# Driving three of sixteen states of a selective scan on TensorE and ScalarE instead of VectorE

## The chip, the cores and the metric

The kernel runs on one core of a Trainium2 chip. A core has five engines with instruction streams of their own: PE (TensorE, the matrix engine), DVE (VectorE), ACT (ScalarE), POOL (GpSimd), and SP (SyncE), which here only issues DMAs. They work on SBUF and on PSUM, the memory that PE writes; POOL works on SBUF tiles alone. Engines wait for one another by semaphores, and each runs its instructions in the written order. The metric is the time of one execution in microseconds (us).

## The reference

Three stages follow one another: a bidirectional selective scan ("Mamba") over four images of 64 channels and 1024 tokens, causal attention, and a bank of spectral filters. The change touches the first. For each batch entry and each of two directions:

```python
xz = x @ W_in
xp, z = (xz[..., :D_INNER], xz[..., D_INNER:])
...
xc = jax.nn.silu(xprev * conv_w[:, 0] + xp * conv_w[:, 1] + conv_b)
xdb = xc @ W_x
...
dt = jax.nn.softplus(dt_r @ W_dt + b_dt)
A = -jnp.exp(A_log)
def step(h, inp):
    dt_t, B_t, C_t, x_t = inp
    dA = jnp.exp(dt_t[:, :, None] * A)
    h = dA * h + (dt_t * x_t)[:, :, None] * B_t[:, None, :]
    y = jnp.einsum('bds,bs->bd', h, C_t)
    return (h, y)
...
y = jnp.moveaxis(ys, 0, 1) + D * xc
y = y * jax.nn.silu(z)
return y @ W_out
```

D_INNER is 128 channels, there are 16 states, and the two directions are added, normalised over groups and added to x.

## The kernel before

The scan stage has 8 units (4 batch entries, directions f and b in turn), and in a unit 16 states s. All big tiles are 128 channels by 1024 tokens in fp32. For each state three things are made and used:

- the **decay** exp(dt * A[s]), by ACT into one of three SBUF tiles `decay` (`decay_of`), or into PSUM for a shared state (`shared_decay_of`);
- the **drive** (dt * x) * B[s]. B[s] is one row that a DMA spreads over 128 partitions into one of four tiles `b_wide`. For most states DVE multiplies it with dt*x in PSUM (`ps_x`) into the one PSUM tile `ps_d` (`drive_step`, L874). For the five shared states 2, 3, 6, 9, 15 POOL does it in SBUF (`share`, L445) from a copy `dtx` of dt*x that ACT makes (`keep_dtx`, L729);
- the **scan** over the tokens, `hidden` = decay * h + drive, by DVE (`scan_step`, L888). Here left is the decay and right the drive; for the wide shared states 3, 6 and 9 the decay lies in `ps_w`, for 2 and 15 in `ps_d`.

POOL then multiplies `hidden` with C[s], also spread by DMA, into `prod` (L455), and PE adds the products into `ps_y` by multiplying them with a unit matrix (`sum_states`, L551), two matmuls of 512 tokens for a state, each of which shows as two records. Of state s the sum is issued three states later (`Y_LAG`). A product may run four ahead of the sums (`PAIR`) and a scan four ahead of the products (`DEEP`).

While DVE scans unit u, PE and ACT prepare unit v = u + 1 in the PSUM tile `ps_w`: z (`gate_in`, `take_z`), the convolution (`conv_in`, `silu_input`, which writes `xc`), the low-rank rows (`low_rank`, `take_low`; they hold B, C and dt's input), dt (`dt_in`, `softplus_exp`, `softplus_ln`, and the sums `add_rectified`, `add_exponential`, `add_logarithm`), all between uses of `ps_w` for the wide decays. DVE makes dt*x for v after state 14 (`dt_x`, L862). At state 1 DVE multiplies the finished sum of unit u - 1 with silu(z) (`gate_of`, L869). In a unit of direction f PE then does the output product of the last batch entry in `ps_y` (`out_product`, L560), ACT takes it (`norm_take`, L690), and PE starts the next sum in `ps_y` with D * xc (`skip_in`, L545).

The order is written out by hand, engine by engine: each `batch` function is a loop over states with conditions that say what follows which state. Batches 1 and 2 are one loop. In the last unit only state 6 is shared, and the first steps of the attention stage are woven in.

Of the kernel before, what the change touches and what calls it, by code (L numbers as in the profile page):

```python
# [26 lines left out]
B = 4  # L27
# [31 lines left out]
POOL_STATES = (2, 3, 6, 9, 15)  # L59
WIDE_SHARED = POOL_STATES[1:4]  # L60
DRIVE_OF = {2: 0, 3: 1, 6: 0, 9: 1, 15: 0}
SHARE = len(POOL_STATES)
SHARE_AHEAD = 3
# [146 lines left out]
def mamba_stage(nc, ins, a, g, e, x1):  # L210
# [6 lines left out]
    with ExitStack() as ctx:  # L217
# [3 lines left out]
        def sem(name):  # L221
# [20 lines left out]
        xc = [sb(f"xc_{d}", [D, L]) for d in DIRS]  # L242
# [7 lines left out]
        rectified = sb("rectified", [D, L])  # L250
        minus_ident = sb("minus_ident", [128, 128])
        skip = [sb(f"skip_{d}", [D, D]) for d in DIRS]
# [24 lines left out]
            out_ready a_log_ready one_plus_ready minus_one_ready dt_summed share_ready share_decay diag_ready minus_ready z_kept sum_step tok_psum tok_ready ln_step ln_rstd xn_ready  # L277
# [5 lines left out]
         gated_ready, out_ready, a_log_ready, one_plus_ready, minus_one_ready, dt_summed, share_ready, share_decay, diag_ready, minus_ready, z_kept, sum_step,  # L283
# [14 lines left out]
        LAST_SHARE = POOL_STATES[2:3]  # L298
# [3 lines left out]

        def driven_before(u, s, last=False):
            return (N - SHARE) * u + s - sum(p < s for p in shared(last))

        def shared_before(u, s, last=False):
            return SHARE * u + sum(p < s for p in shared(last))

# [16 lines left out]
        with nc.Block() as block:  # L325

            @block.sync
            def _(sp):
# [39 lines left out]

                def spread(wide, row, done):
                    sp.dma_start(wide[:, :], bass.AP(bc_rows.tensor, row * L, [[0, 128], [1, L]])).then_inc(done, 16)  # L370

                def spread_b(u, i, s):
                    if u or s >= BC_DEEP:
                        drive_done(*divmod(u * N + s - BC_DEEP, N))
                    spread(b_wide[s % BC_DEEP], i * 2 * N + s, b_in[s % BC_DEEP])
# [5 lines left out]
                def unit(u, i):  # L381
                    sp.wait_ge(bc_out, 16 * (u + 1))
                    for s in range(N):
                        spread_b(u, i, s)
# [17 lines left out]
            def _(pool):  # L402
# [38 lines left out]
                def share(u, s):  # L441

                    pool.wait_ge(dtx_kept, u + 1)
                    pool.wait_ge(b_in[s % BC_DEEP], 16 * (u * (N // BC_DEEP) + s // BC_DEEP + 1))
                    nc.gpsimd.tensor_tensor(drive[DRIVE_OF[s]][:, :], dtx[:, :], b_wide[s % BC_DEEP][:, :], ALU.mult).then_inc(share_ready, 1)  # L445

                def batch(b, first=False, last=False):
                    for i in range(2):
                        u = 2 * b + i
                        for s in range(N):  # L450
# [6 lines left out]
                            if s + SHARE_AHEAD in shared(last and i == 1):  # L457
                                share(u, s + SHARE_AHEAD)
                            if s + SHARE_AHEAD - N in shared(last and i == 0) and not (last and i == 1):
                                share(u + 1, s + SHARE_AHEAD - N)  # L460
# [1650 lines left out]
```

## Time and profile before

| | us |
|---|---|
| Median of 3 runs | 945.99 (944.32 to 949.4) |
| The profiled execution: its time | 945.53 |
| its span, from first to last instruction | 943.8 |
| DVE busy over the span | 711.9 (75%) |
| PE busy | 829.2 (88%) |
| POOL busy | 549.7 (58%) |
| ACT busy | 508.9 (54%) |

The shares are means over three stages with different limits, so each stage has to be read by itself: the scan stage runs to about 486 us, attention to about 640 us, the filters to the end. The granted clock of PE (PEclk, as a share of 2.4 GHz) has two levels, 1.2 and 2.4 GHz; a value between 0.5 and 1.0 is a stretch with both.

### The profile page before, as it was taken

The numbers are of one execution on the slowest core, as the hardware profiler recorded it, in microseconds if no ns is written. First come the engines' busy times: TensorE is split into PE (matmuls) and PEld (weight loads), VectorE is DVE, ScalarE is ACT, GpSimd is POOL, SyncE is SP. The second block draws the span as 40 slices with busy tenths as digits, with TensorE's granted clock in tenths as the row PEclk, the third lists the DMA queues.
The fourth block names the chain that finished last, engine by engine and source line by source line (L and its number), as shares of the span: only waits on it lengthen the run. The fifth ranks groups of instructions, "written<-read, shape, count | busy, mean of one in ns | idle before, by whom it ended". The sixth has DMA issues, their size and how long they took to land. (4 is left out here: it accounts for less than half of the span.)

```text
span 943.8 us, 10168 instructions
## 1 busy us (share of the span) xinstructions
PE 829.2 (88%) x2974; PEld 487.8 (52%) x2974; DVE 711.9 (75%) x767; ACT 508.9 (54%) x702; POOL 549.7 (58%) x373
## 2 busy tenths in 40 slices
PE   5579897979899898985587899989999999999997
PEld 1224342433333333332134554548888888888886
DVE  1999999999999999999965445655666655566655
ACT  4645666556566566643315456555555554555554
POOL 4678989999998998976736965303222121222120
PEclk9799999999999999997987999999999999999999
DMA  7959897889969898896609800001433433233433
GB/s 177 335 211 331 312 334 276 339 285 330 324 255 367 312 321 307 288 325 230 209 0 134 162 0 1 1 1 46 134 106 117 134 94 130 90 105 118 134 96 82
DMA packets 75924, 178.22 MB, mean 189 GB/s; under 512 B 24578, under 2 KB 25620, under 8 KB 75876
## 3 DMA queue, kind: packets, MB, share of 16 engines
q1 hardware_dynamic: 75892, 177.85, 57.8%
q8 instruction: 13, 0.21, 0.1%
q14 instruction: 19, 0.16, 0.1%
HBM read 175.57 MB, written 2.26 MB: 188 GB/s over the span
## 5 line engine op out<-in xcount | busy, mean ns | idle before, releaser
L455 POOL TENSOR_TENSOR prod<-hidden,c_wide 128x1024 f32<-128x1024 f32 x128 | 300.2, 2358 | 64.1 <-DVE hidden L888 60.4
L551 PE MATMUL ps_y<-prod,ident 128*128 128x512 f32 x512 | 242.7, 618 | 31.7 <-POOL prod L455 31.5
L888 DVE TENSOR_TENSOR_SCAN hidden<-decay,ps_d 128x1024 f32<-128x1024 f32 x92 | 209.9, 2282 | 8.3
L1923 PE MATMUL ps_conv<-hankel,u_high 128*128 128x512 f32 (+1 forms) x768 | 215.3, 361 | 0.0
L551 PEld LDWEIGHTS ps_y<-prod,ident 128*128 128x128 f32 x512 | 98.1, 197 | 172.0 <-issue 116.7
L1923 PEld LDWEIGHTS ps_conv<-hankel,u_high 128*128 128x128 f32 x768 | 138.6, 189 | 25.5 <-DVE u_t L1786 0.2
L1923 PE MATMUL ps_conv<-hankel,u_low 128*128 128x512 f32 (+1 forms) x384 | 138.1, 360 | 0.0
L2040 DVE TENSOR_TENSOR stack<-ps_conv,stack 64x512 fp32r<-64x512 f32 x128 | 88.3, 690 | 62.0 <-ACT stack L2007 59.6
L1751 POOL CAST block_mix<-even 128x256 fp32r (+1 forms) x32 | 12.7, 398 | 208.5 <-PE sums L1792 208.5
L2040 DVE TENSOR_TENSOR qk<-ps_conv,qk 64x512 fp32r<-64x512 f32 x128 | 88.3, 690 | 50.2 <-ACT qk L2007 47.5
L874 DVE TENSOR_TENSOR ps_d<-ps_x,b_wide 128x1024 f32<-128x1024 f32 x92 | 113.4, 1232 | 4.6
L2007 ACT ACTIVATE stack<-ps_conv 64x512 fp32r<-64x512 f32 x128 | 76.0, 594 | 74.3 <-PE ps_conv L1923 72.4
L2007 ACT ACTIVATE qk<-ps_conv 64x512 fp32r<-64x512 f32 x128 | 76.0, 594 | 63.2 <-PE ps_conv L1923 61.2
L445 POOL TENSOR_TENSOR drive<-dtx,b_wide 128x1024 f32<-128x1024 f32 x36 | 84.9, 2357 | 6.4 <-ACT dtx L729 6.4
L1923 PEld LDWEIGHTS ps_conv<-hankel,u_low 128*128 128x128 f32 x384 | 72.8, 190 | 13.8
L734 ACT ACTIVATE decay<-dt_b,a_neg_b 128x1024 f32<-128x1024 f32 x48 | 53.2, 1140 | 35.9 <-DVE hidden L888 35.5
L888 DVE TENSOR_TENSOR_SCAN hidden<-ps_w,drive 128x1024 f32<-128x1024 f32 x22 | 50.1, 2279 | 0.0
L734 ACT ACTIVATE decay<-dt_f,a_neg_f 128x1024 f32<-128x1024 f32 x44 | 48.2, 1137 | 2.0 <-DVE dt_f L852 0.9
L1472 DVE TENSOR_REDUCE max_parts<-sums 128x1 f32<-128x512 f32 (+1 forms) x48 | 27.4, 598 | 26.5 <-PE sums L1147 17.1
L1060 POOL TENSOR_TENSOR small<-small,minus_half 128x8 f32<-128x8 f32 x4 | 6.6, 1645 | 56.5 <-DVE small L1442 56.5
L1340 ACT ACTIVATE probs<-ps_t 128x512 f32<-128x512 f32 (+1 forms) x48 | 24.8, 522 | 22.5 <-PE ps_o L1192 22.2
L888 DVE TENSOR_TENSOR_SCAN hidden<-ps_d,drive 128x1024 f32<-128x1024 f32 x14 | 32.1, 2291 | 2.3 <-ACT ps_d L740 1.2
(283 smaller groups left out, 1154.5 us busy)
## 6 DMA issues: line engine op xcount, KB each, us to landing
b_wide<-bc_rows SPq DMA_DIRECT2D x128, 512.0 KB, 5.6
c_wide<-bc_rows SPq DMA_DIRECT2D x128, 512.0 KB, 5.3
hankel<-filters SPq DMA_DIRECT2D x32, 1026.0 KB, 5.2
plus<-in_M_phi_plus SPq DMA_DIRECT2D x2, 1024.0 KB, 12.8
minus<-in_M_phi_minus SPq DMA_DIRECT2D x2, 1024.0 KB, 18.0
x_pair<-in_x SPq DMA_DIRECT2D x2, 768.0 KB, 8.2
bc_rows<-mixed_and_low SPq DMA_DIRECT2D x8, 128.0 KB, 4.7
out<-plus SPq DMA_DIRECT2D x8, 128.0 KB, 3.6
```

The source lines that it names most:

```text
L445: nc.gpsimd.tensor_tensor(drive[DRIVE_OF[s]][:, :], dtx[:, :], b_wide[s % BC_DEEP][:, :], ALU.mult).then_inc(share_ready, 1)
L455: nc.gpsimd.tensor_tensor(prod[k % PAIR][:, :], hidden[k % DEEP][:, :], c_wide[s % BC_DEEP][:, :], ALU.mult).then_inc(prod_ready, 1)
L551: mm = nc.tensor.matmul(out, ident[:, :], halves(prod[k % PAIR])[h], start=False, stop=(k % N == N - 1))
L734: nc.scalar.activation(decay[decay_slot(s, last)][:, :], dt[i][:, :], ACT.Exp, scale=a_neg[i][:, s:s + 1]).then_inc(decay_ready, 1)
L874: nc.vector.tensor_tensor(ps_d[:, :], ps_x[:, :], b_wide[s % BC_DEEP][:, :], ALU.mult).then_inc(drive_ready, 1)
L888: nc.vector.tensor_tensor_scan(hidden[k % DEEP][:, order], left[:, order], right[:, order], 0.0, ALU.mult, ALU.add).then_inc(hidden_ready, 1)
L1340: nc.scalar.activation(probs[n % 2][:, 0:hi - lo], ps_t[n % 2][:, 0:hi - lo], ACT.Exp).then_inc(probs_ready, 1)
L1472: nc.vector.tensor_reduce(max_parts[:, i, at // H:at // H + 1], ps_s[c % 2][:, 0:n], AX.X, ALU.max, negate=True).then_inc(part_ready, 1)
L1751: nc.gpsimd.tensor_copy(dst[:, :, 0, :], src).then_inc(e.block_step, 1)
L1923: mm = nc.tensor.matmul(out, pairs[q][wp][:, 2 * delta + source, :], rows, start=(delta == 0 and term == 0), stop=(delta == 2 * half + 1 a ...
L2007: nc.scalar.activation(stacks[slot][0:C, source, b, :, half * 2 * HEAD:(half + 1) * 2 * HEAD], ps_conv[source][lanes(b), half, :, :], ACT. ...
L2040: nc.vector.tensor_tensor(low, ps_conv[source][lanes(b), half, :, :], high.bitcast(F32), ALU.subtract).then_inc(conv_low, 1)
```

## The change

1. States 3, 7 and 10 (`TURNED_STATES`) get their drive in another way. After `keep_dtx`, PE transposes dt*x, so that tokens lie on partitions (`turn_dtx`: 4 transposes of the second half, 8 of the low-rank rows that hold B, 4 of the first half, all in `ps_w`), and ACT copies the results to `dtx_t` and `b_t` (`take_turned`). In this layout B[s] is one number per partition, so for each of the three states ACT makes the drive with 8 scaled copies of 128x128 (`scale_drive`), and PE transposes it back into `ps_d` (`turn_drive`, 8 transposes), while DVE scans the state before, which is a wide shared one. In the last unit only state 7 is turned.
2. POOL drives four states (2, 6, 9, 15) instead of five; the wide ones are 2, 6 and 9. In the last unit it drives 2 and 6 instead of 6. DVE drives 9 states in a unit instead of 11 (13 instead of 15 in the last).
3. Turned states need no `b_wide`, so 13 loads a unit go in turn to the four tiles instead of 16, by a table (`SLOT_ORDER`).
4. `ps_y` is started by ACT (`skip_in`: D * xc written to `ps_y`) instead of PE, and max(dt, 0) is written over `ps_w` by ACT instead of being copied out and added by PE. `xc` is one tile instead of two.
5. Order. Sum 13 is issued ahead of the turning of dt*x at a unit's end, then comes sum 14, then z of the unit that is prepared next, then sum 15; z came after sum 15 before. The decays 3 to 8 and the takes of z on ACT move with it. `low_rank` in direction f moves from behind sum 2 to behind sum 3. The unit matrices in other types are made later in the first unit.

The core of the diff:

```diff
-POOL_STATES = (2, 3, 6, 9, 15)
+POOL_STATES = (2, 6, 9, 15)
+TURNED_STATES = (3, 7, 10)
+WIDE_SHARED = POOL_STATES[0:3]
...
+        SLOT_ORDER = (0, 1, 2, 3) * 2 + (0, 1, 2) + (0, 1, 2, 3) * 3 + (0, 1, 2)
...
-                    pe.wait_ge(dtx_ready, u)
+                    pe.wait_ge(dtx_t_ready, 3 * u)
                     project(i, b, w_gate[i], z_ready)
...
+                def turn_dtx(u):
+                    def turn(half):
+                        for t in range(half * SPANS, (half + 1) * SPANS):
+                            mm = nc.tensor.transpose(ps_w[:, t * 128:(t + 1) * 128], dtx[:, t * 128:(t + 1) * 128], ident[:, :])
+                        mm.then_inc(dtx_turned, 1)
+                    pe.wait_ge(dtx_kept, u + 1)
+                    turn(1)
+                    for t in range(TILES):
+                        mm = nc.tensor.transpose(ps_w[:, t * C:(t + 1) * C], dt_low[BC_ROW:, t * 128:(t + 1) * 128],
+                                                 ident[BC_ROW:, BC_ROW:])
+                    mm.then_inc(dtx_turned, 1)
+                    pe.wait_ge(dtx_t_ready, 3 * u + 2)
+                    turn(0)
+                def turn_drive(u, s, last=False):
+                    scanned(u, s - 2)
+                    for half in range(2):
+                        pe.wait_ge(drive_t_ready, 2 * turned_before(u, s, last) + half + 1)
+                        for t in range(half * SPANS, (half + 1) * SPANS):
+                            mm = nc.tensor.transpose(ps_d[:, t * 128:(t + 1) * 128], drive_t[:, t, :], ident[:, :])
+                    mm.then_inc(drive_turned, 1)
...
+                def skip_in(u, i, taken=0):
+                    at_least(act, gated_ready, u)
+                    at_least(act, g.mixed_ready, taken)
+                    nc.scalar.activation(ps_y[:, :], xc[:, :], ACT.Copy, scale=cols[i][:, 1:2]).then_inc(skip_ready, 1)
...
-                        nc.scalar.activation(rectified[:, :], ps_w[:, :], ACT.Relu).then_inc(relu_ready, 1)
+                        nc.scalar.activation(ps_w[:, :], ps_w[:, :], ACT.Relu).then_inc(relu_ready, 1)
...
+                def scale_drive(u, s, last=False):
+                    act.wait_ge(dtx_t_ready, 3 * u + 3)
+                    at_least(act, drive_turned, turned_before(u, s, last))
+                    for t in range(TILES):
+                        part = nc.scalar.activation(drive_t[:, t, :], dtx_t[:, t, :], ACT.Copy, scale=b_t[:, t, s:s + 1])
...
+                            if s == 5:
+                                scale_drive(u, 7)
+                                decay_of(u, i, 7)
+                                decay_of(u, i, 8)
+                            if s == 6:
+                                if i == 0 and not first:
+                                    norm_squares(nc, act, g, b - 1, soft[0:C, :], mixed[:, :])
+                                scale_drive(u, 10)
```

On DVE, states 6 to 10 of a unit read like this before (L874 is the drive, L888 the scan):

```order
L874 TENSOR_TENSOR ps_d<-ps_x,b_wide 128x1024
L888 SCALAR_TENSOR_TENSOR hidden<-ps_w,drive 128x1024
L888 SCALAR_TENSOR_TENSOR hidden<-decay,ps_d 128x1024
L874 TENSOR_TENSOR ps_d<-ps_x,b_wide 128x1024
L888 SCALAR_TENSOR_TENSOR hidden<-decay,ps_d 128x1024
L874 TENSOR_TENSOR ps_d<-ps_x,b_wide 128x1024
L888 SCALAR_TENSOR_TENSOR hidden<-ps_w,drive 128x1024
L888 SCALAR_TENSOR_TENSOR hidden<-decay,ps_d 128x1024
```

and like this now (L988 is the drive, L1005 the scan):

```order
L1005 SCALAR_TENSOR_TENSOR hidden<-ps_w,drive 128x1024
L1005 SCALAR_TENSOR_TENSOR hidden<-decay,ps_d 128x1024
L988 TENSOR_TENSOR ps_d<-ps_x,b_wide 128x1024
L1005 SCALAR_TENSOR_TENSOR hidden<-decay,ps_d 128x1024
L1005 SCALAR_TENSOR_TENSOR hidden<-ps_w,drive 128x1024
L1005 SCALAR_TENSOR_TENSOR hidden<-decay,ps_d 128x1024
```

The drives of states 7 and 10, which stood ahead of the scans of 6 and 9, are gone.

On PE, the end of the first unit and the start of the next read like this before (L551 is a sum, two rows of it one state; L520 ends dt, L486 with packed_in is z, L545 the start of `ps_y`):

```order
L520 MATMUL ps_w<-dt_b,ident 128x512 x2
L551 MATMUL ps_y<-prod,ident 128x512 x12
L486 MATMUL ps_w<-x_pair,packed_in_f 128x512 x2
L545 MATMUL ps_y<-xc_b,skip_b 128x512 x2
```

and like this now (L578 transposes dt*x, L584 B, L605 is a sum, L524 z, L596 the turned drive of state 3):

```order
L558 MATMUL ps_w<-dt_b,ident 128x512 x2
L605 MATMUL ps_y<-prod,ident 128x512 x8
L578 MATMUL ps_w<-ident,dtx 128x128 x4
L584 MATMUL ps_w<-ident,mixed_and_low 128x64 x8
L578 MATMUL ps_w<-ident,dtx 128x128 x4
L605 MATMUL ps_y<-prod,ident 128x512 x2
L524 MATMUL ps_w<-x_pair,packed_in_f 128x512 x2
L605 MATMUL ps_y<-prod,ident 128x512 x2
L596 MATMUL ps_d<-ident,drive_t 128x128 x8
```

Sums 10 to 13 now stand ahead of the turning, sum 14 between it and z, sum 15 behind z.

On PE, states 3 to 10 of a unit of direction f (here the last batch entry's) read like this now (L614 is the output product, L546 the low-rank rows, L552 dt):

```order
L596 MATMUL ps_d<-ident,drive_t 128x128 x8
L614 MATMUL ps_y<-gated_f,packed_inner_f 64x512
L614 MATMUL ps_y<-gated_b,packed_inner_b 64x512
L614 MATMUL ps_y<-gated_f,packed_inner_f 64x512
L614 MATMUL ps_y<-gated_b,packed_inner_b 64x512
L524 MATMUL ps_w<-x_pair,w_conv_b 128x512 x2
L605 MATMUL ps_y<-prod,ident 128x512 x8
L596 MATMUL ps_d<-ident,drive_t 128x128 x8
L546 MATMUL ps_w<-xc,packed_inner_b 104x512 x2
L605 MATMUL ps_y<-prod,ident 128x512 x6
L596 MATMUL ps_d<-ident,drive_t 128x128 x8
L605 MATMUL ps_y<-prod,ident 128x512 x2
```

The turned drive of state 7 stands behind the sums of states 0 to 3, and that of state 10 behind the sums of 4 to 6.

## Rows read from the trace of the kernel before

**Rows 1.** Windows; columns: stretch, length, busy PE, PEld, DVE, ACT, POOL, PEclk, DMA, GB/s.
```profile
300.00:400.00 100.00, 89.94 (x190) 35.63 (x190) 96.79 (x60) 63.23 (x62) 92.78 (x41) 0.95 0.88 303
500.00:944.00 444.00, 421.45 (x2091) 324.11 (x2091) 256.73 (x459) 234.54 (x433) 142.35 (x174) 0.97 0.34 89
```

**Rows 2.** Windows, one unit of dir f (batch 3).
```profile
357.46:411.41 53.95, 50.24 (x111) 20.13 (x110) 52.16 (x33) 34.29 (x35) 49.33 (x23) 0.97 0.87 317
```

**Rows 3.** Timeline of DVE in that unit; columns: start, length (us), line, tiles.
```profile
357.46 1.23 DVE L874 TENSOR_TENSOR ps_d<-ps_x,b_wide 128x1024 f32<-128x1024 f32 x1
358.83 2.29 DVE L888 TENSOR_TENSOR_SCAN hidden<-decay,ps_d 128x1024 f32<-128x1024 f32 x1
...
364.72 1.20 DVE L869 TENSOR_TENSOR gated_b<-ps_y,gate_b 128x1024 f32<-128x1024 f32 x1
...
377.69 1.23 DVE L874 TENSOR_TENSOR ps_d<-ps_x,b_wide 128x1024 f32<-128x1024 f32 x1
378.84 2.28 DVE L888 TENSOR_TENSOR_SCAN hidden<-ps_w,drive 128x1024 f32<-128x1024 f32 x1
381.03 2.26 DVE L888 TENSOR_TENSOR_SCAN hidden<-decay,ps_d 128x1024 f32<-128x1024 f32 x1
383.33 1.23 DVE L874 TENSOR_TENSOR ps_d<-ps_x,b_wide 128x1024 f32<-128x1024 f32 x1
```

**Rows 4.** Timeline of PE in and after that unit.
```profile
365.97 1.25 PE L560 MATMUL ps_y<-gated_f,packed_inner_f 128*64 128x512 f32 x2 [2.41 <-DVE gated_b L869]
...
370.30 1.02 PE L560 MATMUL ps_y<-gated_b,packed_inner_b 128*64 128x512 f32 x2
...
382.97 8.75 PE L551 MATMUL ps_y<-prod,ident 128*128 128x512 f32 x20
...
446.86 1.06 PE L619 MATMUL ps_w<-ident,late 128*64 128x128 f32 x8 [1.08 <-DVE late L898]
```

**Rows 5.** Timeline of PE at an earlier start of a unit.
```profile
251.76 1.98 PE L551 MATMUL ps_y<-prod,ident 128*128 128x512 f32 x4 [1.30 <-POOL prod L455]
```

**Rows 6.** Windows after the gaps of rows 5 and 4, and around rows 7.
```profile
252.00:256.00 4.00, 3.46 (x8) 1.20 (x7) 3.86 (x3) 0.50 (x1) 4.00 (x2) 1.00 0.81 258
367.00:370.00 3.00, 3.00 (x5) 0.92 (x4) 2.97 (x3) 2.97 (x3) 3.00 (x2) 0.50 0.74 249
502.00:508.00 6.00, 3.60 (x14) 2.68 (x14) 2.40 (x10) 3.63 (x11) 5.38 (x6) 0.50 1.41 156
```

**Rows 7.** Timeline of PE, eight transposes in the attention stage.
```profile
505.01 1.92 PE L1109 MATMUL sums<-ident,xn 128*64 128x128 f32 x8 [2.40 <-ACT xn L1292]
```

**Rows 8.** Timeline of ACT in and before that unit, and one half-width copy.
```profile
355.13 1.02 ACT L729 ACTIVATE dtx<-ps_x 128x1024 f32<-128x1024 f32 x1
...
371.36 1.02 ACT L690 ACTIVATE mixed_and_low<-ps_y 64x1024 f32<-64x1024 f32 x1 [0.92 <-PE ps_y L560]
...
494.22 0.60 ACT L1282 ACTIVATE tok<-sums 128x512 f32<-128x512 f32 x1 [0.20 <-PE sums L1100]
```

**Rows 9.** Timeline of ACT, eight scaled copies of 128x64.
```profile
502.94 2.02 ACT L1292 ACTIVATE xn<-cen,small 128x64 f32<-128x64 f32 x8 [1.54 <-POOL small L1056]
```

**Rows 10.** Timeline of PE in the first unit.
```profile
26.01 3.34 PE L486 MATMUL ps_w<-x_pair,packed_in_b 128*128 128x512 f32 x4 [3.87 <-DVE ps_x L854]
```

**Rows 11.** Timeline of ACT in the first unit.
```profile
27.17 1.02 ACT L729 ACTIVATE dtx<-ps_x 128x1024 f32<-128x1024 f32 x1 [0.29 <-DVE ps_d L874]
```

**Rows 12.** Timeline of DVE in the first unit.
```profile
35.82 2.29 DVE L888 TENSOR_TENSOR_SCAN hidden<-ps_d,drive 128x1024 f32<-128x1024 f32 x1 [1.19 <-ACT ps_d L740]
...
39.28 2.28 DVE L888 TENSOR_TENSOR_SCAN hidden<-ps_w,drive 128x1024 f32<-128x1024 f32 x1
...
48.47 2.28 DVE L888 TENSOR_TENSOR_SCAN hidden<-decay,ps_d 128x1024 f32<-128x1024 f32 x1
```

**Rows 13.** Timeline of DVE in the last unit.
```profile
443.98 2.83 DVE L898 TENSOR_TENSOR late<-soft,small 128x512 f32<-128x512 f32 x1 [0.61 <-POOL small L471]
```

**Rows 14.** Timeline of POOL in the last unit.
```profile
442.30 1.65 POOL L471 TENSOR_TENSOR small<-small,minus_half 128x8 f32<-128x8 f32 x1
```

More of the change, by code:

```diff
@@ L297, in mamba_stage, with wide, turned, decayed_before @@
         AHEAD = 2
-        LAST_SHARE = POOL_STATES[2:3]
+        LAST_SHARE = (2, 6)
+        LAST_TURNED = (7,)
         def shared(last):
             return LAST_SHARE if last else POOL_STATES
+        def wide(last):
+            return WIDE_SHARED[1:2] if last else WIDE_SHARED
+        def turned(last):
+            return LAST_TURNED if last else TURNED_STATES
         def driven_before(u, s, last=False):
+            return (N - SHARE - TURNED) * u + s - sum(p < s for p in shared(last) + turned(last))
+        def decayed_before(u, s, last=False):
             return (N - SHARE) * u + s - sum(p < s for p in shared(last))
@@ L307, in shared_before, with turned_before, spread_order, b_slot @@
             return SHARE * u + sum(p < s for p in shared(last))
+        def turned_before(u, s, last=False):
+            return TURNED * u + sum(p < s for p in turned(last))
+        def spread_order(last):
+            return [(i, s) for i in range(2) for s in range(N) if s not in turned(last and i == 1)]
+        SLOT_ORDER = (0, 1, 2, 3) * 2 + (0, 1, 2) + (0, 1, 2, 3) * 3 + (0, 1, 2)
+        def b_slot(i, s, last):
+            at = spread_order(last).index((i, s))
+            return SLOT_ORDER[at] if at < len(SLOT_ORDER) else at - len(SLOT_ORDER)
+        def b_loads(b, i, s, last):
+            slot = b_slot(i, s, last)
+            rank = sum(b_slot(j, p, last) == slot for j, p in spread_order(last) if (j, p) < (i, s))
+            return 16 * (b * SLOT_ORDER.count(slot) + rank + 1)
         def own_states(last):
@@ L383, in unit @@
                     for s in range(N):
-                        spread_b(u, i, s)
+                        if s not in turned(u == 2 * B - 1):
+                            spread_b(u, i, s)
                         if u or s:
@@ L507, in low_rank @@
                     for h, out in enumerate(halves(ps_w)):
-                        mm = nc.tensor.matmul(out[0:DT_ROW + R, :], w_x[i], halves(xc[i])[h], start=True, stop=True)
+                        mm = nc.tensor.matmul(out[0:DT_ROW + R, :], w_x[i], halves(xc)[h], start=True, stop=True)
                     mm.then_inc(xdb_ready, 1)
@@ L930, in batch @@
                                 dve.wait_ge(dtx_kept, 1)
-                            if s in shared(final) and s in WIDE_SHARED:
-                                drive_step(u, s + 1, final)
-                            elif s not in shared(final) and not (s - 1 in shared(final) and s - 1 in WIDE_SHARED):
-                                drive_step(u, s, final)
+                            if s not in shared(final) + turned(final):
+                                drive_step(b, i, s, last)
                             scan_step(u, i, s, final)
```

191 lines of the change are left out of this document (115 added, 76 removed).

## The prediction

> **What bounds the kernel now.** I read the windows first, to split the span by stage. In the scan stage DVE is busy 96.79 of 100 us, POOL 92.78, PE 89.94, ACT 63.23; behind it PE takes 421.45 of 444 us [rows 1], and nothing there is edited, so what the scan stage gains or loses moves everything behind it by the same amount. One unit alone says more: 53.95 us with DVE at 52.16, PE at 50.24, POOL at 49.33 and ACT at 34.29 [rows 2]. DVE sets the pace, but PE is only 1.9 us behind it. The timeline of DVE gives the grid that all later steps are held against. From a drive to its scan it is 1.37 us, from a scan to the next drive 2.30, from a scan straight to the next scan 2.19, and a drive in front of a wide scan costs 1.15 [rows 3]. The sum of the finished unit is gated 7.26 us after a unit's start, until 8.46 [rows 3].
>
> **What DVE no longer does.** The drives of states 7 and 10 stood ahead of the scans of 6 and 9, so 1.15 us leaves at each: 2.3 us a unit. State 3 gives nothing, since it was POOL's before; scans 2 and 3 and drive 4 are the same instructions in another order. I write times in the new unit from its start: scan 2 at 8.5, scan 3 at 10.7, scan 5 at 18.0, scan 6 at 20.2, scan 7 at 22.4, scan 9 at 28.3, the end U at 51.65.
>
> **What takes over, and its price.** Eight transposes (the last of the rows) take 1.06 us [rows 4] at the high clock, and 1.92 [rows 7] where the granted clock is 0.50, which is 1.2 GHz [rows 6]; four take 0.6 or 1.0. Scaling one state is eight copies of 128x128 on ACT. The nearest row is eight scaled copies of 128x64, 2.02 us [rows 9]; a copy of 512 columns takes 0.60 and one of 1024 takes 1.02 [rows 8], so 64 more columns are 0.05 each, and eight copies come to 2.45 us. No row shows that width; below it lies 2.02, above it twice that, 4.0, and I take 2.45, because the cost of a column is measured. ACT gains 3 x 2.45, 1.0 for the start of ps_y and some 1.5 of copies, 9.9 us, and has 44 of 51.65: it fits. A sum is 1.75 us (five in 8.75 [rows 4]). PE loses two such groups (the start of ps_y and max(dt, 0)), 3.5 us, and gets 3 x 1.06 and some 2.0 for turning dt*x and B, 5.2 us. That is 50.24 + 1.7 = 51.9 against 51.65, so PE is now level with DVE, and about 1.9 us of the 50.24 are time at half clock: the output product took from 365.97 to 371.32, 5.35 us [rows 4], where eight records at the spacing of the sums, 0.44, need 3.5.
>
> **Three places where a turned drive can be late.**
>
> *State 3 and the gate, at the seven changes of unit.* dt*x is kept at 355.13 + 1.02 [rows 8], 1.3 us ahead of the new unit. From there, at the high clock: four transposes 0.6, eight of B at most 1.0, the copy of B 0.35 (by the 0.60 for 512 columns), four transposes 0.6, then sum 14, z and sum 15, 1.75 each. Sum 15 is done 6.6 us into the unit, the gate needs it at 7.26: 0.65 to spare. Behind z, its copy and the decay of state 2, 1.0 each, end near 7.0, and scan 2 is at 8.5. The scaling of state 3 ends at 4.5, the turning starts when scan 1 ends at 7.26 and is done at 8.4; scan 3 is at 10.7. Price nothing, with the 0.65 as the whole cover; behind the gate stand scan 2 and with it all of DVE.
>
> *State 7 in direction f, three units.* The gate ends at 8.5. The output product takes 3.5 us (5.35 as in rows 4), ACT's take 1.1, its start of ps_y 1.0, sums 0 to 3 7.0, the turning 1.06: 22.2 at the best, 24.0 with half clock in the product, 25.7 if half clock lasts two more sums. Scan 7 is due at 22.4. The scaling of 7 ends near 20 and does not decide. So the bounds are 0 and 3.3 us. Each such unit of before had one half-clock stretch just here, so I take 1.3, nearer to the middle case. State 10 then has 1 us to spare behind sum 6. In direction b there is no output product, the sums start some 2 us earlier, and I take nothing.
>
> *The first unit.* dt*x is kept at 28.2 [rows 11]. PE has been idle, and z ran there in 3.34 us [rows 10], half clock. The chain (1.0, 1.9, 0.35, 1.0, a copy of 0.6, z 3.34, its copy and the decay 2.0, hand-overs 0.4) ends at 38.8, where scan 2 began at 35.82 [rows 12]. The scaling of 3 stands behind that on ACT, then a small exp and the decay of 3: scan 3 at 42.6 and not 39.28. The weights of the experts on DVE follow, 7.0 us (39.28 + 2.2 to 48.47 [rows 12]), and drive 4, which stood ahead of scan 3, comes behind them: scan 4 at 53.2 and not 48.47. That is 4.7 late, less the 2.3: the first unit loses 2.4. At the high clock the same chain comes out 1.8 late, less 2.3: a gain of 0.5. I take the loss, since rows 10 is the nearest.
>
> **The last unit** saves the drive of 2, 1.3 us. The drive of 7 saves nothing: behind scan 6 DVE waits until 443.98 for a step of POOL that ends at 443.95 [rows 13, 14] and hangs on product 5, which does not move.
>
> **At nothing**: POOL's fifth share (it only loses work, and was not the bound), three loads less of the 32 a unit, and the single xc, whose next writer stands behind both readers anyway. Their cover is DVE's 51.65; if DVE were free, POOL would be next.
>
> **The sum** against the profiled execution of 945.53: first unit +2.4; three units b at -2.3, -6.9; three units f at -2.3 + 1.3, -3.0; last unit -1.3. Together -8.8, 936.7 us. The median of the runs shown lies 0.46 above that execution: 937.2.
>
> **The rivals.**
>
> *All on time.* The clock stays high: the first unit -0.5, six units -13.8, the last -1.3: -15.6, 930.4 on the same footing. For it: the gap of 2.41 us ahead of the output product, behind which the clock was 0.50 [rows 4, 6], is gone, since the turning of 3 now stands in it. Against it: PE is level with DVE.
>
> *The gates are late.* If the half-clock stretch moves to the end of the unit, into sum 14, z and sum 15, its 1.85 us eat the 0.65 and make each gate 1.2 late: 7 x 1.2 = 8.4, total -0.4, 945.6: no change. For it: between the sums and the transposes PE waits for ACT twice. Against it: after a gap of 1.30 us [rows 5] the clock stayed at 1.00 [rows 6], and the new gaps are about as long.
>
> *PE becomes the bound, and it is slower.* Half clock at both places: on top of the late gates state 7 of the f units is 3.3 us late, not 1.3, and a sum more each, since nothing of PE's loop is left to absorb it: 3 x 2.2 = 6.6, total +6.2, 952.2. It decides from 1.7 us more in each f unit, where the total passes 4.7.
>
> The Trainium skill, "TensorE: Matmul & The Clock Gate", section "A second HAM failure mode: psum-queue depth-cycling", says that many short idles between groups of matmuls are enough to make the clock swing between its levels, which speaks for these two rivals and against the change. By it the time would be 945.6 to 952.2; by rows 5 and 6 alone it would be 930.4 to 937.2. I weigh the rows more, as they are this kernel's.
>
> **How the numbers follow.** My forecast gets 0.48, all on time 0.15, late gates 0.22, PE as bound 0.15. About 0.5%, 4.7 us, is what a measurement of this kernel can tell from no change: 941.3 and 950.7 are the limits. The forecast's own range is 933 to 942.5, so nearly all of it, with the fast rival, is faster: 0.60. The late gates and the forecast's tail make 0.25 of no change, and 0.15 is slower. The range from 930 to 949 leaves out the slow rival, a fifth of the late gates and a tip of the fast one, 0.2 in all.
>
> **What would show it.** Right: DVE's units of direction b near 51.7 us; the scans of 7 and 10 start 2.2 us behind those of 6 and 9 there; in f units PE's turning of 7 ends 1 to 2 us late; scan 4 of the first unit near 53 us. Wrong: a wait of DVE for the sum ahead of the gate in each unit; the eight scaled copies well above 2.5 us, so that the wide decay of state 9 is what scan 9 waits for; or half clock in more than a tenth of the scan stage.

## The result, and the profile after

| | before | changed |
|---|---|---|
| median, runs | 945.47 us, 8 runs | 941.14 us, 8 runs (939.2 to 942.2) |
| profiled execution, span | 945.53, 943.8 us | 942.0, 940.2 us |

The ratio is 0.9958, 95% interval 0.994 to 0.9976: 4.3 us or 0.42% less. The sign was as forecast, the size half of it (8.3 us by these medians). A second comparison on another chip gave 0.9962.

First the profile by units. A unit is taken from its first drive on DVE to the next unit's, the last one to its gate.

| unit | before | changed | difference | forecast |
|---|---|---|---|---|
| first | 61.86 | 64.39 | +2.53 | +2.4 |
| three of direction b | 53.58, 54.17, 54.10 | 53.41, 53.60, 53.52 | -1.32 | -6.9 |
| three of direction f | 53.92, 53.93, 53.95 | 52.32, 52.40, 52.80 | -4.28 | -3.0 |
| last, to the gate | 74.56 | 73.54 | -1.02 | -1.3 |

With -0.14 ahead of the first unit and +0.63 behind the last gate this is the -3.6 us of the two spans. So one row holds the whole miss, that of direction b. What DVE waited for, in the changed kernel (us in total, times, longest):

```profile
DVE hidden L1005 <- ACT ps_w L828: 6.2, 4, 3.5
DVE hidden L1005 <- ACT decay L822: 5.4, 5, 1.3
DVE ps_d L988 <- DMA b_wide<-bc_rows: 3.0, 3, 1.1
DVE late L1015 <- POOL small L509: 1.9, 1, 1.9
DVE hidden L1005 <- PE ps_d L596: 1.0, 2, 0.6
```

None of these is a gate of the seven unit changes: in this execution all were on time. Three of the four waits for `ps_w` and three of the five for `decay` are in b units, the three for `b_wide` in f units. In the second b unit, the timeline of DVE (its first drive, scans 6 and 7 with their waits, the next unit's first drive):

```profile
195.88 1.23 DVE L988 TENSOR_TENSOR ps_d<-ps_x,b_wide 128x1024 f32<-128x1024 f32 x1
...
217.48 2.29 DVE L1005 TENSOR_TENSOR_SCAN hidden<-ps_w,drive 128x1024 f32<-128x1024 f32 x1 [0.85 <-ACT ps_w L828]
220.98 2.29 DVE L1005 TENSOR_TENSOR_SCAN hidden<-decay,ps_d 128x1024 f32<-128x1024 f32 x1 [1.21 <-ACT decay L822]
...
249.48 1.23 DVE L988 TENSOR_TENSOR ps_d<-ps_x,b_wide 128x1024 f32<-128x1024 f32 x1
```

What released them is ACT, and the timelines of PE and of ACT in that stretch show why ACT was late. PE (state 3 turned, sum 0, `conv_in`):

```profile
203.26 1.09 PE L596 MATMUL ps_d<-ident,drive_t 128*128 128x128 f32 x8 [0.51 <-DVE hidden L1005]
207.54 3.75 PE L605 MATMUL ps_y<-prod,ident 128*128 128x512 f32 x4 [3.19 <-ACT ps_y L743]
211.09 2.77 PE L524 MATMUL ps_w<-x_pair,w_conv_f 128*128 x4
```

And on ACT in the same stretch:

```profile
206.30 1.10 ACT L743 ACTIVATE ps_y<-xc,packed_inner_b 128x1024 f32<-128x1024 f32 x1
...
213.90 1.11 ACT L737 ACTIVATE xc<-ps_w,packed_inner_f 128x1024 f32<-128x1024 f32 x1 [3.00 <-PE ps_w L524]
...
216.33 1.12 ACT L828 ACTIVATE ps_w<-dt_b,a_neg_b 128x1024 f32<-128x1024 f32 x1
217.38 2.43 ACT L815 ACTIVATE drive_t<-dtx_t,b_t 128x128 f32<-128x128 f32 x8
219.72 2.17 ACT L822 ACTIVATE decay<-dt_b,a_neg_b 128x1024 f32<-128x1024 f32 x2
```

PE has turned state 3 and comes to sum 0 (L605), which waits 3.19 us for ACT's start of `ps_y` (L743). Behind that wait PE ran mostly at half clock (the window; the third number from the end is the granted clock):

```profile
206.00:214.00 8.00, 6.46 (x9) 2.81 (x10) 7.80 (x5) 4.97 (x6) 6.66 (x3) 0.57 0.73 233
```

So the sum takes 3.75 us instead of some 1.9, and only behind it comes `conv_in` (L524, `w_conv_f`), which takes 2.77 us and is done 17.98 us into the unit. ACT waits 3.00 us for it at the silu that makes `xc` (L737). Behind that silu stand a table load, the decay of 6 (216.33 + 1.12, scan 6 at 217.48), the eight scaled copies of 7 and the decay of 7 (scan 7 at 220.98). In f units `conv_in` stands ahead of sum 0, with the output product.

The same unit before, which began at 195.26 (sum 0 and `conv_in` on PE, silu and decay of 6 on ACT, scan 6 on DVE). PE:

```profile
205.54 1.88 PE L551 MATMUL ps_y<-prod,ident 128*128 128x512 f32 x4
...
209.63 3.68 PE L486 MATMUL ps_w<-x_pair,w_conv_f 128*128 x4 [2.21 <-DVE hidden L888]
```

ACT there:

```profile
213.35 1.11 ACT L678 ACTIVATE xc_f<-ps_w,packed_inner_f 128x1024 f32<-128x1024 f32 x1 [1.92 <-PE ps_w L486]
...
215.77 1.12 ACT L740 ACTIVATE ps_w<-dt_b,a_neg_b 128x1024 f32<-128x1024 f32 x1
```

And DVE there:

```profile
217.23 2.28 DVE L888 TENSOR_TENSOR_SCAN hidden<-ps_w,drive 128x1024 f32<-128x1024 f32 x1
```

`conv_in` was done 18.05 us into the unit there, as late as now, though sum 0 waited for nothing: it had to wait for a scan itself, and it took 3.68 us at half clock (granted 0.54 from 209.6 to 213.3). The decay of 6 ended at 216.89, 0.34 us ahead of its scan. That was the tightest of the three b units of before: in the other two `conv_in` was done after 16.43 and 16.35 us, and the decay of 6 had 1.36 and 2.03 us to spare. In the changed kernel all three units have the wait of sum 0 (2.42, 3.19 and 3.34 us) and half clock behind it, and `conv_in` is done after 17.56 to 17.98 us. The scans have moved up, this chain has not, and 2.43 us of scaled copies stand in it ahead of the decay of 7.

What the clock has to do with it shows in a second trace of the same kernel (e0 below). In its third b unit, which began at 303.79, sum 0 waits as long, but behind it the granted clock is 1.00. Sum 0 and `conv_in` on PE there:

```profile
315.48 1.96 PE L605 MATMUL ps_y<-prod,ident 128*128 128x512 f32 x4 [3.22 <-ACT ps_y L743]
317.27 1.88 PE L524 MATMUL ps_w<-x_pair,w_conv_f 128*128 x4
```

`conv_in` is done 15.36 us into that unit, no scan waits for a decay, and the unit takes 51.26 us. So the waits of the b units need two things: `conv_in` behind sum 0, which waits for ACT, and half clock behind that wait.

Back in the first trace, the f unit that follows the second b unit, on DVE (scan 7, drive 11), and then on SP (the norm's store, c of 9, b of 11):

```profile
272.25 2.29 DVE L1005 TENSOR_TENSOR_SCAN hidden<-decay,ps_d 128x1024 f32<-128x1024 f32 x1 [0.57 <-PE ps_d L596]
...
283.47 1.23 DVE L988 TENSOR_TENSOR ps_d<-ps_x,b_wide 128x1024 f32<-128x1024 f32 x1 [0.99 <-DMA b_wide<-bc_rows]
```

SP's queue ahead of it:

```profile
273.27 0.50 SPq L139 DMA_DIRECT2D gn_rows<-gn_sums  x1
273.81 0.58 SPq L404 DMA_DIRECT2D c_wide<-bc_rows  x1
274.44 0.43 SPq L404 DMA_DIRECT2D b_wide<-bc_rows  x1
```

State 7 is turned late by 0.57 us, and drive 11 waits 0.99 us for its row. Ahead of that row on the queue is a store of 0.5 KB (L139). It costs twice. SP first waits for ACT's squares, which come behind the new scaled copies (SP's waits in the stretch from 262 to 290 us):

```profile
SPq L139 <- ACT soft L132: 3.5, 1, 3.5
```

And of the row, issued at 274.44, as of the rows of C on either side of it, next to nothing moved until 278 (the last two columns of the window are the share of the DMA engines and GB/s); DVE got it 9 us after its issue:

```profile
274.00:278.00 4.00, 4.00 (x10) 1.71 (x9) 3.93 (x3) 3.92 (x9) 4.00 (x3) 1.00 0.03 8
```

Before, the store stood on this queue too, but the load right behind it (issued at 273.17) was the row that DVE needed at 279.00, and DVE waited for none. Now it is the second behind it.

The first unit, on DVE (scans 2 to 4):

```profile
38.17 2.29 DVE L1005 TENSOR_TENSOR_SCAN hidden<-ps_w,drive 128x1024 f32<-128x1024 f32 x1 [3.47 <-ACT ps_w L828]
41.78 2.29 DVE L1005 TENSOR_TENSOR_SCAN hidden<-decay,ps_d 128x1024 f32<-128x1024 f32 x1 [1.32 <-ACT decay L822]
...
52.35 2.29 DVE L1005 TENSOR_TENSOR_SCAN hidden<-decay,ps_d 128x1024 f32<-128x1024 f32 x1
```

### The profile page after: what moved, and what is told of

Same layout as the page of the kernel before. It is cut to its first block and busy times, and to the rows that moved or that the text cites. A ratio compares the mean times of both kernels' runs of the same rounds, so it can differ in the third digit from the quotient of the medians.

```text
span 940.2 us, 10888 instructions
## 1 busy us (share of the span) xinstructions
PE 836.6 (89%) x3218; PEld 509.2 (54%) x3218; DVE 694.8 (74%) x749; ACT 579.9 (62%) x910; POOL 537.2 (57%) x367
## 5 line engine op out<-in xcount | busy, mean ns | idle before, releaser
L605 PE MATMUL ps_y<-prod,ident 128*128 128x512 f32 x512 | 248.6, 628 | 35.5 <-ACT ps_y L743 21.5
L1005 DVE TENSOR_TENSOR_SCAN hidden<-decay,ps_d 128x1024 f32<-128x1024 f32 x98 | 223.8, 2283 | 13.7 <-ACT decay L822 5.4
L605 PEld LDWEIGHTS ps_y<-prod,ident 128*128 128x128 f32 x512 | 97.9, 200 | 162.6 <-issue 124.8
L988 DVE TENSOR_TENSOR ps_d<-ps_x,b_wide 128x1024 f32<-128x1024 f32 x76 | 93.6, 1232 | 7.3 <-DMA b_wide<-bc_rows 3.0
L483 POOL TENSOR_TENSOR drive<-dtx,b_wide 128x1024 f32<-128x1024 f32 x30 | 70.9, 2362 | 8.1 <-DMA b_wide<-bc_rows 8.0
L822 ACT ACTIVATE decay<-dt_b,a_neg_b 128x1024 f32<-128x1024 f32 x50 | 55.3, 1140 | 26.6 <-DVE hidden L1005 26.2
L1005 DVE TENSOR_TENSOR_SCAN hidden<-ps_w,drive 128x1024 f32<-128x1024 f32 x22 | 50.0, 2274 | 6.3 <-ACT ps_w L828 6.2
L815 ACT ACTIVATE drive_t<-dtx_t,b_t 128x128 f32<-128x128 f32 x176 | 53.6, 387 | 0.2
L822 ACT ACTIVATE decay<-dt_f,a_neg_f 128x1024 f32<-128x1024 f32 x48 | 52.2, 1137 | 1.3 <-DVE dt_f L965 0.9
L1585 DVE TENSOR_REDUCE max_parts<-sums 128x1 f32<-128x512 f32 (+1 forms) x48 | 27.4, 598 | 24.2 <-PE sums L1260 13.4
L596 PE MATMUL ps_d<-ident,drive_t 128*128 128x128 f32 x176 | 26.2, 290 | 17.9 <-DVE hidden L1005 12.5
L596 PEld LDWEIGHTS ps_d<-ident,drive_t 128*128 128x128 f32 x176 | 21.0, 148 | 34.1 <-issue 15.6
```

Source lines behind the costliest of these rows:

```text
L596: mm = nc.tensor.transpose(ps_d[:, t * 128:(t + 1) * 128], drive_t[:, t, :], ident[:, :])
L605: mm = nc.tensor.matmul(out, ident[:, :], halves(prod[k % PAIR])[h], start=False, stop=True, skip_group_check=True)
L815: part = nc.scalar.activation(drive_t[:, t, :], dtx_t[:, t, :], ACT.Copy, scale=b_t[:, t, s:s + 1])
L822: nc.scalar.activation(decay[decay_slot(s, last)][:, :], dt[i][:, :], ACT.Exp, scale=a_neg[i][:, s:s + 1]).then_inc(decay_ready, 1)
L988: nc.vector.tensor_tensor(ps_d[:, :], ps_x[:, :], b_wide[slot][:, :], ALU.mult).then_inc(drive_ready, 1)
L1005: nc.vector.tensor_tensor_scan(hidden[k % DEEP][:, order], left[:, order], right[:, order], 0.0, ALU.mult, ALU.add).then_inc(hidden_ready, 1)
```

## The experiments

Twelve runs, four to a chip, each group of four beside runs of the kernel before on the same chip. All medians are of 6 to 12 runs, those of before of 17 or 20.

| kernel | us | before | ratio (95% interval) |
|---|---|---|---|
| e1: conv_in first | 938.13 | 947.04 | 0.9915 (0.9884 to 0.9947) |
| e2: norm's queue | 938.22 | 947.04 | 0.9913 (0.9886 to 0.9940) |
| e3: e1 + e2 | 934.45 | 947.04 | 0.9865 (0.9834 to 0.9897) |
| e4: 10 not turned | 953.11 | 947.04 | 1.0064 (1.0039 to 1.0090) |
| e0: changed, again | 942.57 | 946.01 | 0.9962 (0.9944 to 0.9981) |
| e5: first unit | 937.79 | 946.01 | 0.9924 (0.9897 to 0.9952) |
| e6: e3 + turn first | 936.94 | 946.01 | 0.9913 (0.9883 to 0.9942) |
| e7: e3 + e5 + e6 | 934.10 | 946.01 | 0.9884 (0.9857 to 0.9911) |
| e8: e7 + late ten | 945.24 | 943.82 | 1.0002 (0.9983 to 1.0022) |
| e9: e3 + e5 | 931.77 | 943.82 | 0.9872 (0.9849 to 0.9896) |
| e10: e9 + late ten | 931.84 | 943.82 | 0.9872 (0.9848 to 0.9896) |
| e11: e3, again | 935.85 | 943.82 | 0.9911 (0.9888 to 0.9935) |

The median of before differs by 3.2 us between the groups, that of a kernel run twice by 1.4 (e0 and the first comparison, e3 and e11). So I compare within a group where I can, and elsewhere the microseconds.

**e0, the changed kernel once more.** It was expected to repeat the ratio (0.994 to 0.998) and the waits of 0.8 to 1.2 us ahead of scans 6 and 7 in b units. The ratio came out, 0.9962. Of the waits the first b unit has both (1.08 and 1.12 us), the second only that of scan 7 (1.21 us), the third none. And one gate, the last of the seven, waits 2.09 us, behind a gap of 2.75 us ahead of sum 13 with a granted clock of 0.55 behind it. So which of these waits a trace of this kernel shows differs from execution to execution with the clock.

**e1, conv_in ahead of sum 0 in b units.**

```diff
-                                if i == 0 and not first:
+                                if ahead and (i == 1 or not first):
                                     conv_in(v, j, bv)
...
-                                if s == Y_LAG and (i == 1 or first):
+                                if s == Y_LAG and i == 0 and first:
                                     conv_in(v, j, bv)
```

> The changed kernel (941.1 us), with one thing moved: in the three units of direction b (the second, fourth and sixth) TensorE issues the next unit's input product (conv_in) ahead of sum 0 instead of behind it, as the f units already do. Theory: the scans of states 6 and 7 wait in b units (0.83 to 1.03 us and 1.12 to 1.21 us) because sum 0 stands 3.2 us on the queue for ScalarE's seeding of ps_y and holds conv_in, and with it ScalarE's silu and all that is queued behind it. Then both waits vanish, some 2.1 us a unit, the b units fall from 53.5 to about 51.4 us, and the time to 934.8 us (933 to 937). Rival: ScalarE is simply full ahead of the decay of 6, with the gate's silu, two table loads and 8 scaled copies; then the waits stay and the time is 941 +- 1 us.

The waits of scans 6 and 7 are gone from all three b units, and the first of them took 51.04 us, where the prediction had 51.65. `conv_in` takes 3.42 us there, so half clock is still in it, but it starts earlier and is done 14.2 us into the unit. But the gain was 3.0 us against the first comparison's median, 4.4 against e0's, not 6.3: the other two b units took 53.28 and 53.12, with a new wait of 1.85 and 1.76 us of the gate for sum 15. In the second b unit, the gate on DVE:

```profile
203.60 1.23 DVE L982 TENSOR_TENSOR gated_f<-ps_y,gate_f 128x1024 f32<-128x1024 f32 x1 [1.85 <-PE ps_y L605]
```

PE ahead of that gate:

```profile
192.72 2.93 PE L605 MATMUL ps_y<-prod,ident 128*128 128x512 f32 x4 [2.58 <-POOL prod L493]
195.44 1.06 PE L578 MATMUL ps_w<-ident,dtx 128*128 128x128 f32 x4
```

And the window around it:

```profile
190.00:199.00 9.00, 6.06 (x23) 3.41 (x23) 8.74 (x6) 4.62 (x6) 9.00 (x5) 0.81 0.94 317
```

Sum 13 waits 2.58 us for its product, and the granted clock behind that gap falls (0.81 over the window, so partly 1.2 GHz): sum 13 takes 2.93 us instead of 1.98, four transposes 1.06 instead of 0.60. This is the prediction's rival of the late gates. POOL makes that product behind its share of state 15, which waited 1.20 us for its row here.

**e2, the norm's two transfers on ScalarE's queue.**

```diff
-                            if s == 9:
-                                store_sums(sp, g, u // 2 - 1)
-                            if s == 11:
-                                load_sums(sp, g, u // 2 - 1)
...
                                     norm_squares(nc, act, g, b - 1, soft[0:C, :], mixed[:, :])
+                                    store_sums(act, g, b - 1)
                                 scale_drive(u, 10)
...
+                            if s == 8 and i == 0 and not first:
+                                load_sums(act, g, b - 1)
```

> The changed kernel with the store and the load of the group norm's sums taken off SyncE's queue and issued by ScalarE in the loop: the store right behind the squares, the load behind the decay at step 8. Theory: the drive of state 11 waits 0.94 to 1.05 us in each of the three f units because its row was issued 1.2 us behind that store, on the same queue, and nothing moves on it for some 4 us; then that wait vanishes and the time falls by 3.0 us to 938.1 us (937 to 939.5). Rival: with 13 loads a unit in four buffers the row comes late anyway, since it cannot be issued before its buffer is free; then the wait stays and the time is 941 +- 1 us, or higher by what ScalarE spends on issuing.

No drive waits for `b_wide` any more, and the gain was 2.9 to 4.4 us. In the same f unit the row of drive 11 is issued at 271.92, 2.5 us earlier (2.1 us, counted from the unit's start), since SP waits for no squares, and rows go on moving:

```profile
273.00:277.00 4.00, 4.00 (x11) 1.83 (x10) 3.93 (x3) 3.47 (x10) 4.00 (x3) 1.00 1.01 310
```

A part is given back: scan 9 waits 0.26 to 0.44 us for its decay, since ACT now issues the store ahead of it.

**e3, both.**

> The changed kernel with both edits: conv_in ahead of sum 0 in b units, and the norm's two transfers issued by ScalarE. Theory: the waits are independent, so the gains add to 2.1 x 3 + 1.0 x 3 = 9.3 us and the time is 931.8 us (930.5 to 934), which is below the kernel before by 1.4%. Rival: with the vector engine at some 51 us a unit GpSimd, with 20 operations of 2.35 us (47 us), or TensorE, comes late in its place; then the gain is half of the sum, about 936.5 us.

The gains of e1 and e2 add (5.9 to 8.8 us): 6.7 us below the first comparison's median, 8.1 below e0's. By the ratios to before it is 1.35% faster, which is the 1.4% expected; the same kernel in another group (e11) is 0.89% faster, so the size of the sum is known no better than that. Waits that are left are turnings of 7 that are late in five units, by 0.39 to 1.31 us, and scan 9's for its decay in the f units, 0.26 to 0.45 us. The gates of b units are on time. The gap ahead of sum 13 is still there, but 2.02 us long, and the clock does not fall:

```profile
192.34 1.98 PE L600 MATMUL ps_y<-prod,ident 128*128 128x512 f32 x4 [2.02 <-POOL prod L488]
```

The same window here:

```profile
190.00:199.00 9.00, 6.61 (x28) 3.54 (x28) 8.74 (x6) 6.56 (x13) 9.00 (x4) 1.00 0.93 326
```

**e4, state 10 driven by DVE again.** The edit takes 10 from `TURNED_STATES`, its `scale_drive`, and makes `SLOT_ORDER` four tiles in turn.

> The changed kernel with one part of the change undone: state 10 is driven by the vector engine again (states 3 and 7 stay turned), so its row is loaded and its 8 scaled copies and 8 transposes fall away in the first seven units. Theory: a turned state saves one drive of 1.23 us wherever its transposes are on time, and those of state 10 are; 7 x 1.23 = 8.6 us come back, less at most 1.0 x 3 where the drive of 11 no longer waits for its row: 946.7 to 949.7 us. Rival: the turning of state 10 gains little, since what it saves on the vector engine is spent on waits behind it: 941 to 943 us.

It came out 10.5 to 12 us above the changed kernel, past both theories. Of that, 6.1 us are two gates that wait for their sums, the longer one on DVE here:

```profile
209.94 1.23 DVE L981 TENSOR_TENSOR gated_f<-ps_y,gate_f 128x1024 f32<-128x1024 f32 x1 [4.43 <-PE ps_y L605]
```

And the sum on PE:

```profile
196.48 2.08 PE L605 MATMUL ps_y<-prod,ident 128*128 128x512 f32 x2 [3.63 <-POOL prod L493]
```

So it does not price state 10 by itself; it shows that taking state 10 back costs more than its drives, and how far one late gate can reach: its unit took 58.98 us.

**e5, the first unit rearranged.** PE projects the second unit's z into `ps_y` ahead of the turning; on ACT:

```diff
-                                take_z(v, j, first=first and i == 0)
-                                shared_decay_of(u, i, WIDE_SHARED[0], z_taken, v)
                                 if first and i == 0:
+                                    shared_decay_of(u, i, WIDE_SHARED[0], dtx_t_ready, 3)
                                     scale_drive(0, TURNED_STATES[0])
+                                else:
+                                    take_z(v, j)
+                                    shared_decay_of(u, i, WIDE_SHARED[0], z_taken, v)
                             if s == 1:
                                 decay_of(u, i, 3)
+                                if first and i == 0:
+                                    take_z(v, j, first=True)
```

> The changed kernel with the first unit alone rearranged: the second unit's z is projected into ps_y, which is idle then, ahead of the turning, so ScalarE makes the decay of 2 and the scaled copies of 3 right after the turned tokens and copies z behind them. Theory: the 2.5 us that the first unit lost are the two waits of 3.47 us (scan 2) and 1.32 us (scan 3) behind turning, projection and copy of z, which use ps_w one after the other; then scan 2 does not wait, scan 3 waits some 1.3 us, the unit falls from 64.4 to 60.9 us and the time by 3.5 us. Rival: the small operations on the expert weights, which follow scan 3 on the vector engine, are held by ScalarE's exponential or take the gain up; then the time falls by less than 1 us.

The theory held, and more: the first unit took 59.08 us (64.62 in e0), scan 2 does not wait, and the time fell by 4.8 us below e0. Scan 3, the only longer wait left there:

```profile
35.09 2.29 DVE L1014 TENSOR_TENSOR_SCAN hidden<-decay,ps_d 128x1024 f32<-128x1024 f32 x1 [1.12 <-ACT decay L825]
```

**e6, the transposes of 7 and 10 ahead of the sum of their step** (two lines moved up).

> The kernel with both edits (conv_in ahead of sum 0 in b units, the norm's transfers on ScalarE's queue), and in all units the transposes of states 7 and 10 ahead of the sum of their step instead of behind it. Theory: what is left of the waits is that the transposes of state 7 stand behind the sums that queued up on TensorE after sum 0 (0.4 to 1.3 us in four units, 3.5 us in all); they end 1 us earlier, and the time falls by 1.5 to 3 us below that kernel's. Rival: the transposes then wait for ScalarE's scaled copies and hold the sums, the clock falls and a gate waits; then there is no gain or a loss of 1 to 3 us.

The rival's time came out, but not its reason, since no gate waits. No wait for a turning is left in the scan stage, but in the first seven units scan 9 now waits 0.64 to 1.25 us for its decay, and the six middle units take 312.4 us together against 313.2 in e3 and 311.5 in e11. The time was 1.1 to 2.5 us above theirs, which lies within the spread between the groups. The wait only moved, as in the second b unit here:

```profile
222.97 2.29 DVE L1003 TENSOR_TENSOR_SCAN hidden<-ps_w,drive 128x1024 f32<-128x1024 f32 x1 [0.66 <-ACT ps_w L823]
```

**e7, all four.**

> All four edits in one kernel: conv_in ahead of sum 0 in b units, the norm's transfers on ScalarE's queue, the first unit rearranged, the transposes ahead of the sums. Theory: the gains add, since each takes away a wait of its own place: 2 x 3 + 1 x 3 + 3.5 + 2 = 14.5 us below the changed kernel, some 927 us by the first comparison's scale, 0.980 to 0.983 of the kernel before. Rival: TensorE's clock at the unit ends takes a part back, and the ratio stays above 0.985.

The rival's ratio came out, 0.9884; of its reason the trace shows one gate that waits 0.52 us. The first unit gave its 4 us (60.46); the six middle units took 313.1 us, no less than in e6.

**e8, the scaled copies of 10 behind the decay of 9.**

```diff
-                                scale_drive(u, 10)
...
                                 shared_decay_of(u, i, WIDE_SHARED[2], dt_low_ready, v + 1)
+                                scale_drive(u, 10)
```

> The kernel with all four edits, and ScalarE's scaled copies of state 10 behind the low-rank copy and the wide decay of 9 instead of ahead of them. Theory: in that kernel every scan of state 9 waits 0.55 to 1.11 us for its decay, which stands behind the 2.45 us of scaled copies of 10, so the wait only moved there when the transposes went ahead of the sums; with the decay first that wait vanishes, scan 10 waits at most 0.5 us for its turning, and the time falls by 2 to 4 us, to 930 to 932 us (ratio to the kernel before 0.983 to 0.986). Rival: state 10's turning is late by as much as is gained, because its decay now stands behind the scaled copies; then the time stays at 934 +- 1 us.

A plain miss, 11 us above e7 and no faster than before. In b units the decay of 9 is still late (0.62 to 0.66 us), that of 10 by 1.22 to 1.31, and a later decay by up to 2.89:

```profile
244.73 2.29 DVE L1012 TENSOR_TENSOR_SCAN hidden<-decay,ps_d 128x1024 f32<-128x1024 f32 x1 [2.89 <-ACT decay L820]
```

The b units took 54.15, 56.37 and 54.62 us, and the first unit 65.46, 5.0 more than in e7. I had counted only the two scans. But the later scaled copies hold the transposes of 10, which in this kernel stand ahead of the sums, and with them all that follows on PE: in the second b unit PE waits 1.93 us for the copies, and the product that begins the next unit's dt starts 37.7 us into the unit. In e10 below, with the same order on ACT and the transposes behind the sums, it starts after 34.0 us.

**e9, e10 and e11, on one chip.**

> Three edits: conv_in ahead of sum 0 in b units, the norm's transfers on ScalarE's queue, the first unit rearranged; the transposes behind the sums of their step, as in the changed kernel. If moving the transposes gained nothing (as the two profiles read, where the wait of scan 7 went to scan 9), this is within 1 us of the kernel with all four, 933 to 935 us. If it gained its 1.5 to 3 us after all, this is at 936 to 937 us.

> The same three edits and the scaled copies of state 10 behind the decay of 9, the transposes behind the sums. Theory: the waits for the turning of 7 (0.4 to 1.2 us) stay and those for the decay of 9 go; 932 to 935 us. If the order of transposes and sums matters once the decay of 9 is on time, this lies 1.5 to 3 us above the kernel that has both.

> The kernel with two edits (conv_in ahead of sum 0 in b units, the norm's transfers on ScalarE's queue), once more beside the three others on one chip, since its earlier runs had another chip. If the first unit's rearrangement is worth its 4 to 5 us beside the other edits too, this lies 4 us above the kernel with three edits, at 937 to 938 us; if the gains do not add, it lies at 934 to 935 us.

e9 and e10 are the fastest kernels, 12 us below before (their intervals lie below that of the changed kernel). e9 is no slower than e7, so moving the transposes gained nothing. The first unit is worth 4.1 us beside the other two edits (e11 against e9). The order of scaled copies and decay in e10 is no gain: its f units are shorter than e9's (51.41, 51.54, 51.89 against 52.16, 52.10, 52.77), its b units longer (51.89, 53.29, 53.72 against 51.03, 52.25, 51.27). But against e8 it is 13.4 us faster, and the two differ only in the order of transposes and sums: with the late copies, the transposes ahead of the sums cost that much, where the second alternative had them gain 1.5 to 3 us.

## Why the prediction was right in direction and wrong in size

**Direction b: the step that failed.** It reads "In direction b there is no output product, the sums start some 2 us earlier, and I take nothing". The sums did start earlier there, and the turning of 7 was on time, but I had asked only for the turned drive of a scan and not for its decay. That decay stands at the end of a chain through `conv_in` and `xc`. In b units `conv_in` stands behind sum 0, and sum 0 now waits 2.42 to 3.34 us for ACT to start `ps_y`, which PE did itself before. Behind that wait PE ran mostly at half clock, a place where the prediction had not looked for it, so `conv_in` was done 17.56 to 17.98 us into the unit and the decays came late for the scans that had moved up by 1.15 us. Of the forecast 2.3 us a unit, 2.0 to 2.2 went into the two waits. Either cause alone is not enough. With the same order and the same wait, but at the high clock, `conv_in` is done after 15.36 us and the unit takes 51.26 (e0; 51.25 in e5). With `conv_in` ahead of sum 0 the waits are gone although `conv_in` is still partly at half clock (e1). That ACT is simply full was wrong.

**The late gates.** Priced at nothing with 0.65 us of cover: right for the first trace of the changed kernel, with little to spare. In e0, the same kernel, one gate of seven waits 2.09 us, in e5 one 1.22 us, in e1 and e4 two each 1.63 to 4.43 us, all behind the half clock that the rival named. It is a real second bound, one gap of PE away. The Trainium skill, "TensorE: Matmul & The Clock Gate", section "A second HAM failure mode: psum-queue depth-cycling", tells of a kernel whose short idles between groups of matmuls made the clock swing between its levels. The traces of e0, e1 and e4 agree, but not every gap here does this: in the changed kernel and in e3 the granted clock stayed at 1.00 behind gaps of 1.97 to 2.15 us at the same place, and once in e0 behind one of 2.69.

**Direction f.** The turning of 7 was late by 0.39 to 0.57 us, not 1.3. In the second f unit the output product ran at high clock, from 257.79 to 261.44, now that the turning of 3 stands in the gap of [rows 4]. In its place came a wait I had not seen, the row of drive 11: 1.05, 0.99 and 0.94 us. I had put "three loads less" among the things at nothing. What counts here is not how many loads there are, but what stands ahead of one on the queue: the norm's store, which waits for ACT, and a row of C. e2 takes the store away, and the wait goes. The two waits come to about the 1.3 of the sum, so the size of that term was luck. The units still saved 1.4 us each, not 1.0; the step from a drive to its scan was shorter in the loop than before (last section).

**The first unit** came out to 0.1 us, +2.53 for +2.4, in part by luck. The reason given holds, turning, z (3.34 us at half clock) and the decay of 2 one after another in `ps_w`, and e5 confirms it. But scan 4 came at 52.35, 0.85 us ahead of the forecast 53.2 (before: 48.47 [rows 12]), and two waits that were not forecast, of scans 7 and 8, took 0.52 and 0.56 us.

**The last unit** saved 1.02 us, forecast 1.3. The wait for POOL's step grew from 0.61 [rows 13] to 1.89, as told.

**The prices.** Eight scaled copies took 2.43 to 2.45 us (2.45 from [rows 8, 9]), eight transposes 1.04 to 1.09 at the high clock (1.06) and 1.97 to 2.19 in the first and the last unit. The sum of the saved drives was right too, even a little low: the b units of e1, e9 and e11 that wait for nothing took 51.03 to 51.27 us, where 51.65 was forecast.

**What stays open.** 0.63 us were lost behind the last gate. Why the clock falls behind one gap and not behind another of the same length, nothing here shows. And e1's gates wait in two units of three: that the late product, the longer gap, the clock and the gate follow from one another there is read from the traces of e1, e3 and e4, not tried one by one.

## What to carry to other kernels

When an engine gets faster, look at every input of the instructions that move up, each with its spare time in the trace of before: here the drives were followed, and a decay that in one unit had 0.34 us to spare was not. When the start of an accumulation moves to another engine, look at what stands behind it on PE: here `conv_in` got the wait of sum 0 and, in most units, the half clock behind it. One trace may show a wait that the next trace of the same kernel does not have, so trace the kernel twice. Follow each kind of unit by its own order on each engine, since even and odd units can differ by one line, and each row by what stands ahead of it on its queue. A wait that is removed can be followed by the next within a microsecond: e6 only moved one, and e8, which looked like its cure, cost 11 us.

## What had not been expected of the hardware

Three rows of 512 KB that were issued within 1.7 us behind a store of 0.5 KB on the same queue moved next to nothing for some 3 us (8 GB/s from 274 to 278); from issue to landing the one that DVE waited for took 9 us, where the median of e2 in that stretch is 5.2. How much of it is the store's own, no run here separates from the order of the rows. The length of a gap of PE did not tell whether the granted clock fell behind it. Ahead of sum 13, gaps of 2.12 us (e1, the last of the seven), 2.17 (e2, the last) and 2.58 (e1) were followed by 0.81 over 9 us and one of 3.63 (e4) by 0.57 over 12 us; gaps of 1.97 to 2.15 (the changed kernel), of 2.46 and 2.69 (e0) and of 2.58 (e5) left it at 1.00. Ahead of sum 0 a gap of 2.42 us was followed by 0.54, and gaps of 3.22 (e0) and 3.38 (e5) left it at 1.00. And from a drive to its scan DVE took 1.26 to 1.27 us in the four units of the loop, but mostly 1.36 to 1.37 in those outside it; before, these were 1.34 and 1.37. Nothing here shows why, and it is some 0.6 us in each unit of the loop.
